# Last stage of a two-layer cross-attention kernel: quantised activations turned by DMA, a product in another bank, a sum moved up

## The edit

The quantised tiles become bf16 on VectorE, by a new instruction each (`xi`, `hi`) that subtracts `MAGIC`, and are turned by DMA from SBUF to SBUF: five transfers a turn from SyncE, four of 128 x 128 for `hiT` and one for `xiT`. The two turns on TensorE and the two copies on ScalarE go. The feed-forward's first product goes to the first bank of `ps_o`, which the head outputs use, in place of `ps_r`. On VectorE the final sum (`y`) stands ahead of the second mixing, `hi` behind it, and `xi` behind the normalisation `xln`.

```diff
@@ -999,9 +999,10 @@
         stat4, mv4, rstd4, am, qs, ds, am2, qs2, ds2 = ([sb(f"p4_{n}{i}", [P, k]) for i in range(2)] for n, k in (
             ("st", 6), ("mv", 2), ("rs", 1), ("am", 1), ("qs", 1), ("ds", 1), ("am2", 1), ("qs2", 1), ("ds2", 1)))
         xln4 = sb("p4_xln", [P, D])
-        xf = [sb(f"p4_xf{i}", [P, D]) for i in range(2)]
-        xiT = [sb(f"p4_xiT{i}", [P, D], BF16) for i in range(2)]
-        hid, hf = ([sb(f"p4_{n}{i}", [P, FF]) for i in range(2)] for n in ("h", "hf"))
+        xf, hf = sb("p4_xf", [P, D]), sb("p4_hf", [P, FF])
+        xi, xiT = ([sb(f"p4_{n}{i}", [P, D], BF16) for i in range(2)] for n in ("xi", "xiT"))
+        hid = [sb(f"p4_h{i}", [P, FF]) for i in range(2)]
+        hi = [sb(f"p4_hi{i}", [P, FC, P], BF16) for i in range(2)]
         hiT = [sb(f"p4_hiT{i}", [P, FC, P], BF16) for i in range(2)]
         y = [sb(f"p4_y{i}", [P, D]) for i in range(2)]
 
@@ -1017,10 +1018,11 @@
             sem(n) for n in ("turned3_x", "xT3_done", "q3_mm", "q3_done", "k3_mm", "k3_done", "v3_mm", "vd_done", "vb3_done"))
         s_mm, sub_done, exp_done, rc_done, o_mm, oT_done, ao_mm, x3_done = (
             sem(n) for n in ("s3_mm", "sub3_done", "exp3_done", "rc3_done", "o3_mm", "oT3_done", "ao3_mm", "x3_done"))
-        mv4_done, rs4_done, bo_done, xi_done, xi_mm, xiT_done, h_mm, h_done, hi_done, hi_mm, hiT_done, y_mm, y_done = (
-            sem(n) for n in ("mv4_done", "rs4_done", "bo3_done", "xi_done", "xi_mm", "xiT_done", "h4_mm", "h4_done", "hi_done", "hi_mm", "hiT_done", "y4_mm", "y4_done"))
+        mv4_done, rs4_done, bo_done, xi_done, h_mm, h_done, hi_done, y_mm, y_done = (
+            sem(n) for n in ("mv4_done", "rs4_done", "bo3_done", "xi_done", "h4_mm", "h4_done", "hi_done", "y4_mm", "y4_done"))
         am_done, ds_done, am2_done, ds2_done = (sem(n) for n in ("am_done", "ds_done", "am2_done", "ds2_done"))
         st = [sem(f"out_st{i}") for i in range(2)]
+        xi_turned, hi_turned = [sem(f"xi_turned{i}") for i in range(2)], [sem(f"hi_turned{i}") for i in range(2)]
         v_step, g_step = sem("v_step3"), sem("g_step3")
         block = ctx.enter_context(nc.Block())
 
@@ -1035,6 +1037,17 @@
                     t, p = ts.at(2)
                     ge(sp, v_mm, 2 * t - 2)
                     sp.dma_start(cT[p][:, :], one(ctxT_in, t)).then_inc(c_ld[p], 16)
+                if ts.has(HI):
+                    t, p = ts.at(HI)
+                    sp.wait_ge(hi_done, t + 1)
+                    ge(sp, y_mm, t - 1)
+                    for c in range(FC):
+                        sp.dma_start(hiT[p][:, c, :], hi[p][:, c, :], transpose=True).then_inc(hi_turned[p], 16)
+                if ts.has(XI):
+                    t, p = ts.at(XI)
+                    sp.wait_ge(xi_done, t + 1)
+                    ge(sp, h_mm, t - 1)
+                    sp.dma_start(xiT[p][:, :], xi[p][:, :], transpose=True).then_inc(xi_turned[p], 16)
                 if ts.has(RES):
                     t, p = ts.at(RES)
                     sp.wait_ge(y_done, t + 1)
@@ -1076,11 +1089,6 @@
                                             start=True, stop=True)
                             if c == HP - 1:
                                 ins.then_inc(s_mm, 1)
-                if ts.has(HID):
-                    t, p = ts.at(HID)
-                    pe.wait_ge(xi_done, t + 1)
-                    pe.wait_ge(xT_done, upto(t, 2 - HID))
-                    pe.transpose(ps_x[:, P:2 * P], xf[p][:, :], ident).then_inc(xi_mm, 1)
                 if ts.has(1):
                     t, p = ts.at(1)
                     pe.wait_ge(xT_done, t + 1)
@@ -1088,7 +1096,6 @@
                         pe.wait_ge(vd_done, max(2 * t - 1 + h, 3 + h))
                         if t == 1:
                             pe.wait_ge(q_done, 1 + h)
-                        ge(pe, (h_done, hiT_done)[h], t - 1 + (HID, HI)[h])
                         for c in range(4):
                             last = pe.matmul(ps_r[:, h, P * c:P * c + P], wq[:, P * (4 * h + c):P * (4 * h + c + 1)], xT[p][:, :], start=True, stop=True)
                         last.then_inc(q_mm, 1)
@@ -1101,6 +1108,7 @@
                     pe.wait_ge(vb_done, t + 1)
                     pe.wait_ge(exp_done, 2 * t + 2)
                     ge(pe, oT_done, 2 * t)
+                    ge(pe, h_done, t + 1 + HID)
                     for c in range(HP):
                         for b, x in ((0, 0), (1, 1), (0, 1), (1, 0)):
                             ins = pe.matmul(ps_o[64 * x:64 * x + 64, b, c, :], vb[p][64 * b:64 * b + 64, c, x, :], pr[p][64 * b:64 * b + 64, x, c, :],
@@ -1110,7 +1118,6 @@
                 if ts.has(2):
                     t, p = ts.at(2)
                     pe.wait_ge(xln_done, t + 1)
-                    ge(pe, xiT_done, t - 2 + HID + 1)
                     ge(pe, xT_done, t)
                     pe.transpose(ps_x[:, 0:P], xln[p][:, :], ident).then_inc(turned_x, 1)
                 if ts.has(1) and ts.at(1)[0] >= 2:
@@ -1119,7 +1126,7 @@
                     keys(t, 1)
                 if ts.has(RES):
                     t, p = ts.at(RES)
-                    pe.wait_ge(hiT_done, t + 1)
+                    pe.wait_ge(hi_turned[p], 16 * FC * (ts.lap(RES) + 1))
                     pe.wait_ge(x3_done, upto(t, -1 - RES))
                     ge(pe, y_done, t)
                     for c in range(FC):
@@ -1135,20 +1142,12 @@
                     for c in range(HP):
                         last = pe.matmul(ps_w[:, 0:D], oT[p][:, c, :, :], wo[:, c, :], start=(c == 0), stop=(c == HP - 1))
                     last.then_inc(ao_mm, 1)
-                if ts.has(HI):
-                    t, p = ts.at(HI)
-                    pe.wait_ge(hi_done, t + 1)
-                    pe.wait_ge(vd_done, 2 * upto(t, 2 - HI))
-                    ge(pe, hiT_done, t)
-                    for c in range(FC):
-                        last = pe.transpose(ps_r[:, 1, P * c:P * c + P], hf[p][:, P * c:P * c + P], ident)
-                    last.then_inc(hi_mm, 1)
                 if ts.has(HID):
                     t, p = ts.at(HID)
-                    pe.wait_ge(xiT_done, t + 1)
-                    pe.wait_ge(vd_done, 2 * upto(t, 2 - HID) - 1)
+                    pe.wait_ge(xi_turned[p], 16 * (ts.lap(HID) + 1))
+                    pe.wait_ge(oT_done, 2 * upto(t, -HID) - 1)
                     ge(pe, h_done, t)
-                    pe.matmul(ps_r[:, 0, :], xiT[p][:, :], wi[0][:, :], start=True, stop=True).then_inc(h_mm, 1)
+                    pe.matmul(ps_o[:, 0, :, :], xiT[p][:, :], wi[0][:, :], start=True, stop=True).then_inc(h_mm, 1)
             turns(pe, NT, BACK, AHEAD, turn, U, 2)
 
         @block.scalar
@@ -1165,11 +1164,6 @@
                 values(t)
 
             def turn(ts):
-                if ts.has(HID):
-                    t, p = ts.at(HID)
-                    act.wait_ge(xi_mm, t + 1)
-                    ge(act, h_mm, t - 1)
-                    act.activation(xiT[p][:, :], ps_x[:, P:2 * P], ACT.Copy, bias=-MAGIC).then_inc(xiT_done, 1)
                 if ts.has(1):
                     t, p = ts.at(1)
                     ge(act, s_mm, 4 * t - 4)
@@ -1203,12 +1197,7 @@
                     act.wait_ge(h_mm, t + 1)
                     act.wait_ge(ds_done, t + 1)
                     ge(act, hi_done, t - 1)
-                    act.activation(hid[p][:, :], ps_r[:, 0, :], ACT.Gelu, scale=ds[p][:, :]).then_inc(h_done, 1)
-                if ts.has(HI):
-                    t, p = ts.at(HI)
-                    act.wait_ge(hi_mm, t + 1)
-                    ge(act, y_mm, t - 1)
-                    act.activation(hiT[p][:, :, :], ps_r[:, 1, :].rearrange("p (c n) -> p c n", c=FC), ACT.Copy, bias=-MAGIC).then_inc(hiT_done, 1)
+                    act.activation(hid[p][:, :], ps_o[:, 0, :, :].rearrange("p c s -> p (c s)"), ACT.Gelu, scale=ds[p][:, :]).then_inc(h_done, 1)
             turns(act, NT, BACK, AHEAD, turn, U, 2)
 
         @block.gpsimd
@@ -1269,7 +1258,7 @@
             steps = Steps(v, v_step)
 
             def turn(ts):
-                steps.turn(ts, NT, {"max": (0, 2), "am2": (HI, 3), "xi": (XI, 4), "mix": (3, 2), "sum": (0, 1), "st4": (-1, 1)})
+                steps.turn(ts, NT, {"max": (0, 2), "am2": (HI, 4), "xi": (XI, 5), "mix": (3, 2), "sum": (0, 1), "st4": (-1, 1)})
 
                 def mix(k):
                     t, p = ts.at(3)
@@ -1338,13 +1327,23 @@
                 if ts.has(HI):
                     t, p = ts.at(HI)
                     steps.passed(qs2_got)
-                    ge(v, hi_mm, t - 1)
-                    v.tensor_scalar(hf[p][:, :], hid[p][:, :], qs2[p][:, :], MAGIC, ALU.mult, ALU.add).then_inc(hi_done, 1)
+                    hf_got = steps.mark(v.tensor_scalar(hf[:, :], hid[p][:, :], qs2[p][:, :], MAGIC, ALU.mult, ALU.add))
                 if ts.has(1) and ts.at(1)[0] >= 2:
                     keys(ts.at(1)[0], 1)
+                if ts.has(RES):
+                    t, p = ts.at(RES)
```

(23 more changed lines are left out.)

## The computation

```python
def _quant_weight(w):
    s = jnp.clip(jnp.mean(jnp.abs(w)), EPS, None)
    wq = jnp.clip(jnp.round(w / s), -1.0, 1.0) * s
    return w + jax.lax.stop_gradient(wq - w)

def _quant_act(x):
    scale = 127.0 / jnp.clip(jnp.max(jnp.abs(x), axis=-1, keepdims=True), EPS, None)
    xq = jnp.clip(jnp.round(x * scale), -128.0, 127.0) / scale
    return x + jax.lax.stop_gradient(xq - x)

def _bitlinear(x, w):
    return jnp.einsum('bsi,oi->bso', _quant_act(x), _quant_weight(w))
...
    h = jax.nn.gelu(_bitlinear(x, w1), approximate=False)
    return _bitlinear(h, w2)
...
x = x + _L0_xattn_ref(_layernorm(x), ctx_1024, ...)
x = x + _L0_ffn_ref(_layernorm(x), ...)       # 16 experts, top 2
x = x + _L1_xattn_ref(_layernorm(x), ctx_1024, ...)
x = x + _L1_ffn_ref(_layernorm(x), w1, w2)
```

## Baseline

| | before |
|---|---|
| median of 3 runs | 793.73 us (793.17 to 797.31) |
| the profiled execution, its own time | 794.62 us |
| its span | 792.8 us |
| granted TensorE clock, mean | 0.936 |
| PE busy, whole span | 656.4 us (83%) |
| DVE busy, whole span | 613.7 us (77%) |
| ACT busy, whole span | 530.5 us (67%) |
| POOL busy, whole span | 450.4 us (57%) |
| in 500 to 611 us: PE, DVE, ACT, POOL busy | 110.68, 91.28, 84.39, 87.12 of 111.00 us |
| the same stretch: granted clock | 1.00 |

### One profiled run, no edit

How to read it: one execution, slowest core, us unless ns; L and a number is a source line. 1 busy time by engine, 2 the same in 40 slices (tenths; PEclk the granted TensorE clock), 3 DMA queues, 4 the chain that set the end, 5 groups by cost and what they waited for, 6 DMA issues and landing times. The chain is left out here.

```text
span 792.8 us, 24088 instructions
## 1 busy us (share of the span) xinstructions
PE 656.4 (83%) x8394; PEld 537.4 (68%) x8394; DVE 613.7 (77%) x1918; ACT 530.5 (67%) x1210; POOL 450.4 (57%) x549
## 2 busy tenths in 40 slices
PE   0578877877977624999977999999999999999965
PEld 0467766766766512777856878888878888888853
DVE  6389999999999652675536788788888888888883
ACT  0689978878876201666624677877787777877764
POOL 2434446766666662000056878777877787776650
PEclk9999999999999555999999999999999999999996
DMA  6570001101100011444310000110001000110000
GB/s 161 170 278 21 22 27 36 41 31 38 38 29 18 28 43 37 130 126 132 110 52 22 23 18 24 29 29 22 26 26 29 27 24 23 28 30 16 13 8 17
DMA packets 52237, 39.65 MB, mean 50 GB/s; under 512 B 7192, under 2 KB 48792, under 8 KB 51736
## 3 DMA queue, kind: packets, MB, share of 16 engines
q1 hardware_dynamic: 35216, 24.07, 10.2%
q0 software_dynamic: 4096, 8.40, 3.5%
q10 hardware_dynamic: 12808, 5.65, 2.6%
HBM read 25.38 MB, written 12.71 MB: 48 GB/s over the span
## 5 line engine op out<-in xcount | busy, mean ns | idle before, releaser
L1231 POOL DMA_INDIRECT p_gy<-slots_out,idx_all x64 | 67.3, 1052 | 107.3 <-POOLq L734 92.1
L477 POOL TENSOR_TENSOR p_pr<-p_pr,p_rc 128x512 f32<-128x512 f32 x64 | 67.8, 1061 | 73.5 <-DVE p_rc L598 72.0
L432 ACT ACTIVATE p_qm<-ps_q,p_bqm,cst 128x128 f32<-128x128 f32 x256 | 92.9, 468 | 0.8
L484 POOL DMA_INDIRECT slots_in<-p_x,idx_all x64 | 64.0, 1000 | 32.3 <-DVE idx_all L584 17.4
L1136 PEld LDWEIGHTS p_w<-l_wo,p_oT 128*128 128x128 f32 x512 | 61.4, 195 | 26.3 <-issue 25.2
L1257 POOL TENSOR_TENSOR p_vd<-p_vd,l_bv 128x1024 f32<-128x1024 f32 x32 | 75.7, 2366 | 0.0
L1051 PE MATMUL p_r<-p_cT,l_wk 128*128 128x128 f32 x512 | 72.2, 286 | 2.8 <-PEq L734 2.6
L311 PE MATMUL ps_s<-p_kb,p_qm 128*128 128x128 f32 x512 | 71.3, 299 | 0.0
L1051 PEld LDWEIGHTS p_r<-p_cT,l_wk 128*128 128x128 f32 x512 | 66.1, 201 | 6.8 <-issue 3.6
L311 PEld LDWEIGHTS ps_s<-p_kb,p_qm 128*128 128x128 f32 x512 | 69.1, 217 | 0.0
L1136 PE MATMUL p_w<-l_wo,p_oT 128*128 128x128 f32 x512 | 65.7, 282 | 3.8 <-DVE p_y L1370 2.4
(11 more groups left out here) (203 smaller groups left out, 1798.2 us busy)
## 6 DMA issues: line engine op xcount, KB each, us to landing
p_xe<-slots_in SPq DMA_DIRECT2D x80, 64.0 KB, 2.0
slots_out<-p_ye ACTq DMA_DIRECT2D x80, 64.0 KB, 1.8
p_cT<-in_ctx_twice SPq DMA_DIRECT2D x32, 128.0 KB, 2.0
x_all<-in_x SPq DMA_DIRECT2D x8, 256.0 KB, 6.6
p_cT<-in_ctx_turned SPq DMA_DIRECT2D x32, 64.0 KB, 1.8
out_x<-p_y SPq DMA_DIRECT2D x32, 64.0 KB, 1.5
slots_in<-p_zeros SPq DMA_DIRECT2D x1, 1024.0 KB, 5.1
gu<-in_L_ffn_gate_w SPq DMA_DIRECT2D x1, 1024.0 KB, 6.3
```

Source lines behind the costliest of these rows:

```text
L432: last = act.activation(qm[p][:, :, j, :], ps_q[:, 0, :].rearrange("p (b s) -> p b s", b=2), ACT.Identity, bias=bqm[:, j:j + 1], scale=mas ...
L477: g.tensor_tensor(probs, probs, rc[p][:, 8 * b:8 * b + 8].unsqueeze(2).broadcast_to([P, 8, S]), ALU.mult).then_inc(pr_done, 1)
L484: g.indirect_dma_start(xbuf, bass.IndirectOffsetOnAxis(ap=idx_all[:, t, k:k + 1], axis=0), x2[:, t, :], None, bounds_check=ZERO - 1, oob_i ...
L1231: g.indirect_dma_start(gy[p][k][:, :], None, ybuf, bass.IndirectOffsetOnAxis(ap=idx_all[:, t, k:k + 1], axis=0)).then_inc(got[p], 16)
```

## A guess before measuring

It took TensorE's 11.2 us turn as the bound, with a VectorE-GpSimd lap nearly as long that would eat the saving. 28 turns at 0 to 0.2 us plus some 3 us of drain gave +3 to +8 us: 798.5 us, range 786 to 809.

## Timing with the edit

The edit cost 1.2% of the run time.

The changed kernel took 805.92 us (median of 4 runs, 803.84 to 806.54), the kernel before 793.45 us beside it: a ratio of 1.0122, 95% interval 1.0091 to 1.0153. It is slower, as forecast, and inside the range; the 12.5 us between the medians lie outside the forecast sum of +3 to +8 us.

A forecast was written before the change was run, and what follows sets the result against it.

The forecast's parts named there:

- the forecast sum: Whole kernel: 28 turns at 0 to 0.2 us more, plus some 3 us after the last tile enters: +3 to +8 us.
- a ring of VectorE and GpSimd: Steady turns: lap from VectorE's normalisation through keys, mixing, statistics and GpSimd's work back, about 10.6 us, becoming 11.2 to 11.5 us.
- TensorE's saving: Steady turns: TensorE loses four turns of h and one of x, gaining 0.6 us, to 10.6 us a turn.
- The ring's size: VectorE-GpSimd lap: about 10.6 us before; `y` 0.35 and `hi` 0.48 us add some 0.75 us, giving 11.2 to 11.5 us.
- the steady term: Steady turns: 28 turns, each 0 to 0.2 us longer.
- its slack: VectorE-GpSimd lap before the change: 0.40 us wait for keys and a few tenths more in other turns, say 0.6 us.
- The drain: End of the stage: the last tile meets four transfers in a row, 1.8 us each, less dropped work: some 3 us.
- The other side: Steady turns: GpSimd has more slack, TensorE's 10.6 us binds, 28 turns save 17 us; about 780 us; chance of faster 0.25.

## Afterwards

### Why the prediction was right in direction, and what was wrong in its sum

**Main cause, stated outright.** The change made the kernel 1.22% slower because of the drain, the end of the stage in which no new tile enters. The last tiles have nothing behind which the turning by DMA could hide: SyncE issues the four transfers of a tile in 4.92 us, 1.14 us later the product starts, and the order on VectorE lets the next tile's conversion begin only after this tile's output sum. The last four output sums are 7.4 us apart in place of 2.6 to 4.1 us, and from the 29th tile's attention sum to the last output sum the kernel takes 55.10 us in place of 42.65 us. With three of the four transfers left out the drain fell to 43.72 us and the kernel to 792.22 us, with unchanged steady turns; with the turning given back to TensorE and ScalarE, and the other bank and the moved sum kept, it took 794.67 us, the same as before (ratio 0.9998).

**That a ring of VectorE and GpSimd would eat TensorE's saving: right in mechanism; it ate most of it.** The forecast was that TensorE sheds 0.6 us a turn, to 10.6 us, while the lap from one normalisation over the mixing, the statistics and GpSimd's biases to the next goes from about 10.6 us to 11.2 to 11.5 us. TensorE did shed that much: its busy time from 500 to 700 us fell from 199.06 to 189.83 us, which over turns of 11.17 and 11.03 us is 11.12 and 10.47 us a turn. The changed kernel's turn is 11.02 us, TensorE waits for GpSimd, VectorE waits 0.74 us a turn ahead of that normalisation, and the chain that ended last went from TensorE (42%) to GpSimd (24%) and VectorE (14%), with the sum and the conversion on it. With the new conversion moved behind the statistics and all else kept, the turn fell by 0.17 us, the time to 799.02 us. Two other moves did not shorten the turn: with the final sum behind the statistics it was 11.00 us (802.18 us), with sum and conversion there 11.11 us (804.59 us); in both TensorE then waits for the late sum, a wait that the ring as forecast does not contain. So the ring is shown by one experiment and the trace, and near it lies another of about the same length.

**The ring's size: too long by 0.2 to 0.5 us, and so the sign of the steady term wrong.** The prediction had 28 turns at 0 to +0.2 us; they were 0.14 us shorter, -4.0 us in all. Two numbers were off. The sum was priced at 0.35 and the conversion at 0.48 us, 0.75 us after overlap; from start to start they take 708.70 - 708.44 = 0.26 us and 709.29 - 708.96 = 0.33 us, 0.59 us together. And the lap's length before was got by guessing its slack at 0.6 us; 11.02 - 0.59 = 10.43 us, an estimate, would make it 0.8 us.

**The drain: right in kind, a quarter in size.** The forecast was some 3 us, from one last tile that meets four transfers in a row at 1.8 us from issue to landing. The step that failed is the count. It counted one tile, and each of the last tiles pays, since in the drain the turn is no longer TensorE's but this chain: three laps of 7.4 us in place of 2.97, 4.06 and 2.60 us, 12.6 us. It also took a plain load's 1.8 us from issue to landing for the turning transfer, which took 2.3 us, and gave the issuing no term: SyncE is busy 1.23 us with each, so the four take 4.92 us to issue, one after the other.

**The range held, the sum did not, and part of that was luck**: the range was 786 to 809 us, and the sum +3 to +8 us, as 0 to some 5 us from the turns and 3 us from the drain. Measured were +12.5 us between the medians; in the pair of profiles it was -4.0 us from the turns, +12.45 us from the drain and +2.7 us from ahead of the changed code, with 11.0 us between the spans. The two errors in the sum had opposite signs, and the range was wide: that the time, 805.92 us, lies in it is in part luck. The other side that the prediction named, TensorE's 10.6 us binding and 780 us, did not come.

### What to carry to other kernels

Work taken off a fully busy engine and given to DMA is worth at most the distance to the next ring: go once round through every engine, by start-to-start times, both sides of each wait, before counting the gain. And a latency hidden by software pipelining comes back in the drain once for each tile that is still in flight (here between the last four outputs, three times), not once: multiply it by the tiles whose order (on the issuing queue, and on the engine that feeds it) keeps them one behind the other.

### What the runs showed of the hardware

A turning transfer of a 128 x 128 bf16 block (32 KB) from SBUF to SBUF kept SyncE's queue for 1.23 us (the row gives least, median and most of 128, in ns), and a plain store of `y` (64 KB) in the same drain 0.58 us:

```profile
L1045 SPq DMA_TRANSPOSE p_hiT<-p_hi x128: 1093/1233/2357, 466.0 to 798.3; - x128
```

```profile
792.20 0.58 SPq L1054 DMA_DIRECT2D out_x<-p_y  x1
```

The Trainium skill, "Advanced Engine Details and Errata", section "X-Bar Transpose (TRN2)", says that such transfers are as fast as regular ones. For these small blocks the trace does not agree: each holds the queue about twice as long as that store and lands 2.3 us after its issue began (median), where the store took 1.5 us in the kernel before; with four in a row the issuing is 4.92 of the 7.43 us of a drain lap.

GpSimd's 128 x 1 product for `ds2` took 206 ns before and 568 ns after:

```profile
L1226 POOL TENSOR_TENSOR p_ds<-p_am,l_ws 128x1 f32<-128x1 f32 x23 | 13.1, 568 | 1.1 <-DVEq L1316 0.8
```

In the timeline it starts at 708.77 us and ends at 709.41 us, just after VectorE's conversion `hi` (708.96 to 709.37 us), and so in 19 of 20 turns; with that conversion moved behind the statistics it took 291 ns. The Trainium skill, "SBUF — State Buffer", section "SBUF: two separate sides", tells of a port pair that VectorE and GpSimd share and that certain instructions of VectorE, or one of GpSimd, hold for their whole length. These rows agree with it but do not isolate it: with the final sum alone behind the statistics, `hi` starts 0.09 to 0.17 us after the product in most turns, and the product then took 0.23 to 0.30 us.
